# A gated cross-attention, expert and feed-forward kernel: the router's logits with the gate weights stationary, small loads on another queue, and zeros on TensorE at the start

**Trace summary.** The page is one execution under the profiler, slowest core; times in us unless marked ns, Lnnn a source line. Parts: engine busy times, 40 slices in busy tenths (PEclk is TensorE's granted clock), DMA queues, the critical chain, the costliest instruction groups (busy, mean ns, idle before and its releaser), DMA issues.

```text
span 588.2 us, 10219 instructions
## 1 busy us (share of the span) xinstructions
PE 561.5 (95%) x3116; PEld 477.4 (81%) x3116; DVE 445.2 (76%) x897; ACT 317.5 (54%) x694; POOL 312.6 (53%) x307
## 2 busy tenths in 40 slices
PE   6999999999999999997799999989999999888996
PEld 3788788888888888875699999879899999777885
DVE  3876488878887788658688888888899999956544
ACT  3855533434334343335677777757777777653432
POOL 4444375756657566304566666656677777630000
PEclk9997999999999999999899999999999999999998
DMA  7700231211222210000112222111111111010002
GB/s 225 297 1 1 77 112 62 79 69 49 89 65 78 66 50 27 0 11 18 37 60 82 79 80 80 62 55 55 54 55 54 54 54 50 23 37 19 0 1 71
DMA packets 24853, 35.82 MB, mean 61 GB/s; under 512 B 3100, under 2 KB 20060, under 8 KB 24572
## 3 DMA queue, kind: packets, MB, share of 16 engines
q1 hardware_dynamic: 24828, 35.51, 18.3%
HBM read 25.93 MB, written 1.18 MB: 46 GB/s over the span
## 4 chain that ended last, share of the span: by engine, by line
PE 88%; DVE 5%; ACT 3%; issue 1%; POOL 1%; DMA 1%; SPq 0%; DVEq 0%; POOLq 0%; ACTq 0%
PE bank L276 25%; PE bank L277 25%; PE bank L278 25%; PE bank L1383 5%; PE bank L1357 2%; PE bank L1340 2%; PE bank L1207 1%; PE bank L1319 1%; PE bank L1313 1%; ACT kraw L602 1%; DMA gates<-in_gates 1%; ACT A L610 1%; PE bank L1233 1%; PE bank L1185 0%; DVE qlo L1031 0%
## 5 line engine op out<-in xcount | busy, mean ns | idle before, releaser
L719 ACT ACTIVATE Pm<-bank,nbias,qsc 128x256 f32<-128x256 f32 x128 | 72.3, 582 | 46.0 <-DVE nbias L1045 46.0
L531 POOL TENSOR_TENSOR Pm<-Pm,prec 128x512 f32<-128x512 f32 x64 | 66.7, 1042 | 53.0 <-DVE nbias L1045 30.6
L657 ACT ACTIVATE hidhi<-hid 128x512 fp32r<-128x512 f32 x48 | 30.3, 632 | 117.4 <-DVE hid L961 98.1
L464 POOL TENSOR_TENSOR wlo<-wraw,whi 128x768 fp32r<-128x768 f32 x24 | 44.1, 1840 | 72.7 <-ACT whi L663 72.7
L957 DVE TENSOR_TENSOR act<-act,CE 128x512 f32<-128x512 f32 x48 | 65.2, 1358 | 19.0 <-ACT act L651 19.0
L276 PE MATMUL bank<-XThi,wlo 128*128 128x512 f32 x192 | 75.0, 390 | 0.0
L278 PE MATMUL bank<-XTlo,whi 128*128 128x512 f32 x192 | 74.7, 389 | 0.0
L277 PE MATMUL bank<-XThi,whi 128*128 128x512 f32 x192 | 74.7, 389 | 0.0
L1041 DVE TENSOR_REDUCE smax<-bank 128x2 f32<-128x512 f32 x64 | 43.8, 684 | 13.3 <-PE bank L278 13.3
L476 POOL TENSOR_TENSOR ksq<-kraw 128x512 f32 (+1 forms) x32 | 44.2, 1381 | 15.0 <-DVE kss L841 9.4
L523 POOL TENSOR_TENSOR qsc<-qss,mhalf 128x4 f32<-128x4 f32 x32 | 32.3, 1010 | 29.0 <-DVE qss L1037 29.0
(11 more groups left out here) (192 smaller groups left out, 1662.1 us busy)
## 6 DMA issues: line engine op xcount, KB each, us to landing
wraw<-in_moe SPq DMA_DIRECT2D x24, 384.0 KB, 3.0
wqraw<-in_wq SPq DMA_DIRECT2D x32, 128.0 KB, 2.1
phhi<-PHhi SPq DMA_DIRECT2D x32, 128.0 KB, 2.0
phlo<-PHlo SPq DMA_DIRECT2D x32, 128.0 KB, 2.1
CE<-combine SPq DMA_DIRECT2D x7, 512.0 KB
wo<-in_wo SPq DMA_DIRECT2D x1, 2048.0 KB, 13.7
wff<-in_wff SPq DMA_DIRECT2D x10, 192.0 KB, 2.6
x<-in_x SPq DMA_DIRECT2D x2, 512.0 KB, 5.9
```

Source lines behind the costliest of these rows:

```text
L464: nc.gpsimd.tensor_tensor(wlo[t][:], wraw[t][:], f32(whi[t][:]), ALU.subtract).then_inc(w_lo, 1)
L531: nc.gpsimd.tensor_tensor(pm, pm, prec[par][:, b, :].unsqueeze(2).broadcast_to([P, 2, SEQ]), ALU.mult).then_inc(s_norm, 1)
L719: act_(Pm[par][:, b, i, :], bank[4 + b][:, tile_cols(i, SEQ)], ACT.Exp, bias=nbias[:, b, i:i + 1], scale=qsc[par][:, 2 * b + i:2 * b + i + ...
```

**Timings so far.**

- median of 3 runs: 588.6 us (588.26 to 589.11)
- the profiled execution's own time: 590.03 us
- its span in the profile: 588.2 us
- TensorE (PE) matmul busy: 561.5 us, 95% of the span
- VectorE (DVE) busy: 445.2 us, 76%
- ScalarE (ACT) busy: 317.5 us, 54%
- GpSimd (POOL) busy: 312.6 us, 53%
- chain that ended last: PE 88%, DVE 5%, ACT 3%

**Reference program.**

```python
x = x + tanh(g_xattn[0]) * L0_xattn(layernorm(x), ctx)     # softmax(q k^T) over 256 context rows
x = x + tanh(g_ffn[0])   * L0_ffn(layernorm(x))            # 32 experts, router below
x = x + tanh(g_xattn[1]) * L1_xattn(layernorm(x), ctx)     # 16 heads, keys normalised (rmsnorm)
x = x + tanh(g_ffn[1])   * L1_ffn(layernorm(x))

# L0_ffn, x of 1024 tokens x 256
logits = x @ gate_weight.T                                 # 1024 x 32
probs = softmax(logits)
top_vals, top_idx = top_k(probs, 8)
renorm = top_vals / sum(top_vals)
num_keep = min(sum(cumsum(renorm) < 0.8) + 1, 8)
rw = top_vals * (arange(8) < num_keep);  rw = rw / sum(rw)
combine = sum(one_hot(top_idx, 32) * rw[..., None], axis=1)
for each expert e:
    g, u = split(x @ w_gate_up[e].T)
    acc += (silu(g) * u) @ w_down[e].T * combine[:, e]
```

**Patch.**

1. The logits are made with the gate weights stationary (high and low parts side by side, 64 columns) and 512 tokens moving, into rows 0 to 63 of a bank: rows 0 to 31 hold high x high plus high x low, rows 32 to 63 low x high. ScalarE copies them out (`lgT`), TensorE turns them back in eight transposes, and VectorE adds the two halves.
2. The last two tiles of key chunk 1 follow the second turning of x. The loop over key chunks 2 and 3 is unrolled, with the turnings of the logits after its second tile. The wait for all keys moves behind the turnings of the combine weights.
3. ScalarE splits the first expert tiles before it copies key chunk 1, GpSimd makes their low parts before its squares, and the squares of key chunks 0 to 3 have a buffer each. GpSimd waits for the combine weights between the second and the third of them; VectorE sums all four after its router work.
4. Four small loads go from the SyncE queue to ScalarE's, and ScalarE loads its table for Exp at the start.
5. TensorE runs nine products of zeros (bf16, 512 columns) before its first projection.

```diff
-        gwhi = place("gwhi", [P, KT, EXPERTS], F32R)
-        gwlo = place("gwlo", [P, KT, EXPERTS], F32R)
+        gws = place("gws", [P, KT, 2 * EXPERTS], F32R)
+        gwhi, gwlo = gws[:, :, 0:EXPERTS], gws[:, :, EXPERTS:2 * EXPERTS]
...
+        lgT = place("lgT", [2 * EXPERTS, TOK], at=o + 9728)
...
+        ksq0 = [place(f"ksq0{c}", [P, 4 * HD], at=lnat + 2048 * c) for c in range(4)]
...
@@ sync engine
-            sp.dma_start(cols[:, 0:TAIL], cols_d).then_inc(ld_small, 16)
-            sp.dma_start(cols[0:FFR, TAIL:NCOLS], tailg_d).then_inc(ld_small, 16)
-            sp.dma_start(cols[FFR:2 * FFR, TAIL:NCOLS], tailu_d).then_inc(ld_small, 16)
-            sp.dma_start(gates[:], gates_d.partition_broadcast(P)).then_inc(ld_small, 16)
@@ gpsimd
+            def first_squares(c):
+                pool.wait_ge(keys_out_ok, 8 * c + 1)
+                kv = kraw[:, 0, c * 512:(c + 1) * 512]
+                nc.gpsimd.tensor_tensor(ksq0[c][:], kv, kv, ALU.mult).then_inc(k_squared, 1)
+
+            for t in range(2):
+                split_low(t, t)
             pool.wait_ge(xt_tr, 4)
-            for c in range(4):
-                if c == 2:
-                    for t in range(2):
-                        split_low(t, t)
-                pool.wait_ge(keys_out_ok, 8 * c + 1)
-                key_squares(0, c, first=c == 0)
-                if c:
-                    key_scale(0, c - 1)
+            for c in range(2):
+                first_squares(c)
+            pool.wait_ge(comb_ok, 1)
+            for c in range(2, 4):
+                first_squares(c)
+            for c in range(3):
+                pool.wait_ge(k_sum_eps, c + 1)
+                key_scale(0, c)
@@ scalar
+            s.dma_start(cols[:, 0:TAIL], cols_d).then_inc(ld_small, 16)
+            s.dma_start(cols[0:FFR, TAIL:NCOLS], tailg_d).then_inc(ld_small, 16)
+            s.dma_start(cols[FFR:2 * FFR, TAIL:NCOLS], tailu_d).then_inc(ld_small, 16)
+            s.dma_start(gates[:], gates_d.partition_broadcast(P)).then_inc(ld_small, 16)
+            s.wait_ge(const, 2)
+            act_(table_out[:], ones[:], ACT.Exp).then_inc(exp_early, 1)
...
-            keys_out(1, range(4), 4)
-            xt_high(0, (0, 1), 0)
-            keys_out(1, range(4, TILES), 4)
-            xt_high(1, (2, 3), 1)
-
...
             for t in range(2):
                 split_first(t)
+            keys_out(1, range(4), 4)
+            xt_high(0, (0, 1), 0)
+            keys_out(1, range(4, 6), 4)
+            xt_high(1, (2, 3), 1)
+            keys_out(1, range(6, TILES), 4)
+            for h in range(2):
+                s.wait_ge(logits, h + 1)
+                act_(lgT[:, tile_cols(h, HALF)], bank[h][0:2 * EXPERTS, :], ACT.Copy).then_inc(lgT_out, 1)
+            keys_out(2, range(3), 4)
             s.wait_ge(lg_sub, 1)
             act_(lg[:], lg[:], ACT.Exp).then_inc(lg_exp, 1)
-            keys_out(2, range(TILES), 4)
+            keys_out(2, range(3, TILES), 4)
@@ vector
-            for c in range(2):
-                key_sums(0, c)
...
-            v.wait_ge(logits, TILES)
-            step(V.tensor_copy(lg[:].rearrange("p a b -> p (a b)"), bank[0][:, 0:TILES * EXPERTS]))
+            v.wait_ge(lg_tr, 2)
+            both = bank[0][:].rearrange("p (t s e) -> p t s e", s=2, e=EXPERTS)
+            step(V.tensor_copy(lg[:], both[:, :, 0, :]))
+            settle()
+            step(V.tensor_tensor(lg[:], both[:, :, 1, :], lg[:], ALU.add))
...
-            for c in range(2, 4):
-                key_sums(0, c)
+            for c in range(4):
+                key_sums(0, c, ksq0[c])
@@ tensor
+            pe.wait_ge(const, 3)
+            for i in range(9):
+                mm(bank[7][:], zeros[:, 0:P], zeros[:], start=True, stop=True)
...
-            key_tiles(1, range(4, TILES), 4)
+            key_tiles(1, range(4, 6), 4)
             pe.wait_ge(x_new, 4)
             xt_transpose(1, (2, 3), 1)
+            key_tiles(1, range(6, TILES), 4)
             pe.wait_ge(gate_split, 1)
-            for tt in range(TILES):
-                pe.wait_ge(xt_lo, 2 if tt < HTILES else 4)
+            for hh in range(2):
+                pe.wait_ge(xt_lo, 2 * hh + 2)
+                c = tile_cols(hh, HALF)
                 for kt in range(KT):
-                    ins = three(mm, bank[0][:, tile_cols(tt, EXPERTS)], XThi[:, kt, tile_cols(tt)], XTlo[:, kt, tile_cols(tt)],
-                                gwhi[:, kt, :], gwlo[:, kt, :], kt == 0, kt == KT - 1)
+                    mm(bank[hh][0:2 * EXPERTS, :], gws[:, kt, :], XThi[:, kt, c], start=kt == 0, stop=False, skip_group_check=True)
+                for kt in range(KT):
+                    ins = mm(bank[hh][0:EXPERTS, :], gwhi[:, kt, :], XTlo[:, kt, c], start=False, stop=kt == KT - 1, skip_group_check=True)
                 ins.then_inc(logits, 1)
-            with pe.Fori(2, 4) as ck:
-                key_tiles(ck, range(TILES), 4)
+            key_tiles(2, range(2), 4)
+            for hh in range(2):
+                pe.wait_ge(lgT_out, hh + 1)
+                for i in range(HTILES):
+                    t = hh * HTILES + i
+                    ins = tr(bank[0][:, t * 2 * EXPERTS:(t + 1) * 2 * EXPERTS], lgT[:, tile_cols(t)],
+                             ident[0:2 * EXPERTS, 0:2 * EXPERTS])
+                ins.then_inc(lg_tr, 1)
+            key_tiles(2, range(2, TILES), 4)
+            key_tiles(3, range(TILES), 4)
...
-            pe.wait_ge(keys_out_ok, 32)
             pe.wait_ge(combR_ok, 1)
...
                 ins.then_inc(comb_tr, 1)
+            pe.wait_ge(keys_out_ok, 32)
             gate_up(0, 0, 0, True)
```

More of the change, by code:

```diff
@@ L232, in flamingo @@
         ctx_wk_hi = sem("ctx_wk_hi"); ctx_wk_lo = sem("ctx_wk_lo"); keys_mm = sem("keys_mm"); keys_out_ok = sem("keys_out_ok")
-        gate_split = sem("gate_split"); logits = sem("logits"); lg_sub = sem("lg_sub"); lg_exp = sem("lg_exp")
+        gate_split = sem("gate_split"); lgT_out = sem("lgT_out"); lg_tr = sem("lg_tr"); logits = sem("logits"); lg_sub = sem("lg_sub"); lg_exp = sem("lg_exp")
         combR_ok = sem("combR_ok"); comb_ok = sem("comb_ok"); ce0_tr = sem("ce0_tr"); ce0_out = sem("ce0_out")
-        silu_early = sem("silu_early")
+        silu_early = sem("silu_early"); exp_early = sem("exp_early")
         comb_tr = sem("comb_tr"); combT_out = sem("combT_out"); comb_st = sem("comb_st"); ce_ld = sem("ce_ld")
@@ L834, in xt_low, with key_sums @@
                     V.tensor_tensor(XTlo[:, kt, c], bank[banks[kt]][:], f32(XThi[:, kt, c]), ALU.subtract).then_inc(xt_lo, 1)
-            def key_sums(m, c):
+            def key_sums(m, c, squares=ksq):
+                if squares is not ksq and c:
+                    v.wait_ge(k_sum_eps, c)
                 v.wait_ge(k_squared, m * 4 + c + 1)
-                V.tensor_reduce(kst[:], ksq[:].rearrange("p (h d) -> p h d", d=HD), AX.X, ALU.add).then_inc(k_summed, 1)
+                V.tensor_reduce(kst[:], squares[:].rearrange("p (h d) -> p h d", d=HD), AX.X, ALU.add).then_inc(k_summed, 1)
                 v.wait_ge(k_summed, m * 4 + c + 1)
@@ L886, in _ @@
             v.wait_ge(ld_gw, 16)
-            step(V.tensor_copy(gwhi[:], gwraw[:]))
+            step(V.tensor_copy(gwhi, gwraw[:]))
             settle()
-            V.tensor_tensor(gwlo[:], gwraw[:], f32(gwhi[:]), ALU.subtract).then_inc(gate_split, 1)
+            V.tensor_tensor(gwlo, gwraw[:], f32(gwhi), ALU.subtract).then_inc(gate_split, 1)
             for b in range(1, BATCH):
```

**Forecast.** TensorE was taken to bound the router. Router 8.2 us plus start 1.2 us gave 9.4 us saved, so 579.2 us, range 576.8 to 582.8; the expert loop only moves.

**Outcome.** Run time stayed within half a per cent, down by 0.47%.

The changed kernel takes 585.1 us (median of 9 runs, 584.25 to 588.53) against 588.4 us for the kernel before (9 runs, 587.61 to 590.08): a ratio of 0.9953, with a 95% interval of 0.9937 to 0.9968. It is faster by about 3 us, where 9.4 us were forecast. The profiled execution took 584.79 us, with a span of 583.0 us.

What follows compares the result with a forecast made beforehand.

Steps and rivals of the forecast that it cites:

- the router term: Router, between the last turning of x and that of the combine weights: 23.1 us shrinks to 14.6, 8.2 us gained after collision.
- the start: Kernel start: zeros make the first four projections fast, small loads no longer hold ACT and VectorE; 1.2 us gained.
- wide products keep the clock: Router on TensorE: assumed that dense wide products keep the clock, the small ones running when it fell.
- the eight turnings of the result: Router on TensorE: eight turnings of the wide logits products' result, put at 1.1 us by a row of the same form.
- the strongest way to the other side: Clock falls anyway in router or first expert tiles, copy and turning eat the gain, zeros delay start: about 590; slower 0.03.
- The vector chain: VectorE, logits to combine weights: 10.1 us before; one added step (0.45) about paid by quiet POOL; ends with the keys.
- The moment at which it starts: VectorE's router chain would start near 43.9 us, after two key tiles and both turnings, and end near 53.8.
- the overrun that was priced: Kernel start: nine zeros overrun the arrival of ctxT, taking some 0.5 us off the 1.7 us gain.

**Why the prediction got its size wrong: the router term held, the start gave nothing, and a stall of 3.0 us was not in the sum.**

The change was forecast to take 9.4 us off 588.6 us; it took off about 3 (median 585.1 against 588.4, ratio 0.9953, 0.9937 to 0.9968). The main cause of what was measured is two effects against each other. The wide logits products make the router some 7.5 us shorter. The same change lets GpSimd subtract at the moment at which VectorE normalises x for the last time, and TensorE's second turning of x comes 3.0 us late for it: with GpSimd's two subtractions moved behind the turning of x, and nothing else changed, the kernel took 581.5 us instead of 585.1. Of these 3.6 us the traces show 3.0 as the stall.

**The router (forecast 8.2 us): right.** The prediction priced the products and the turnings at full clock, and took it that wide products keep the clock. With the stall removed and the start put back as it was, so that only the router and the orders around it differ, the kernel took 581.14 us against 588.83, a gain of 7.7 us. In the profiles the stretch from the first turning of x to the expert loop was then 20.3 us (35.55 to 55.84) against 28.4 (35.33 to 63.75), 8.1 us shorter. One term was too large: the eight turnings of the result were put at 1.1 us, by a row of larger turnings, and took 0.64. What the prediction named as the strongest way to the other side, a clock that falls all the same, did not come: in all four profiles with wide products it was 1.00 through the router and through the first expert tiles, up to 100 us.

Putting the 48 small products back into the kernel without the stall brought it from 581.5 to 588.9 us, and the profiles split these 7.4 us. The 48 small products would take 5.3 us at the 0.11 us apart that they show at clock 1.00; the wide products and the turnings take 1.84 + 0.64 = 2.5 us: 2.8 us come from that. The rest is the clock. It fell to 0.50, 1.2 GHz of 2.4, 2.4 us into the small products (at 42.57 us), and stayed there for 10.0 us. It slowed the rest of the small products, which took 7.9 us in all, so 2.6 lost, and eleven key products behind them, which took 4.8 us instead of 2.5, so 2.3 lost. That makes 4.9 us for the clock and 7.7 for both, 0.3 more than the medians show. What the engine did before it fell was not rest: its row is busy for 8.00 of 8.00 us, with products of 32 columns back to back. Whether their few columns or the weight load that each of them brings matters for the clock, no run separates. The Trainium skill, "TensorE: Matmul & The Clock Gate", "What's actually happening", says that the default state is throttled and activity releases the throttle. This case agrees in that the clock is 1.00 through the router with products of 512 columns, and adds that a row of small products without a gap did not keep it there.

**The vector chain (it must keep up): right in its length.** From reading the logits to the combine weights it took 9.9 us (47.28 to 57.15), forecast with 9.9. One step more cost 0.46 us, and the scaling of the logits took 0.42 us instead of the 1.09 us it took before, when GpSimd squared keys beside it. TensorE went into the turning of the combine weights with no rest.

**The moment at which it starts: wrong, and this is the step that failed.** The prediction had VectorE's chain begin near 43.9 us, behind a second turning of x that waits for nothing: its sum has no term for a rest of TensorE there. Behind its two key tiles the turning could have started at 37.8 us. It starts at 40.94, and the chain begins at 47.28. The order on GpSimd had changed too: its subtractions for the first expert tiles, 3.63 us, had stood behind the turning and stand ahead of it now. They began at 37.01 us, VectorE's last two normalisations at 37.07, and those took 3.72 us, 1.89 and 1.91 us each, where the pair in the kernel before took 0.74. TensorE rested for 2.94 us. The prediction read the diff of GpSimd's order as GpSimd being quiet in the router, which it is, and did not ask beside which VectorE instruction the moved work now runs. With the subtractions moved back behind the turning, the pair took 0.74 us again and the second turning started 2.4 us behind the first instead of 5.4. The Trainium skill, "SBUF — State Buffer", "Who interferes with whom", states the rule: the second pair of VectorE's ports is GpSimd's only one, `tensor_scalar` from SBUF to SBUF can take both pairs, and whoever issues first holds the pair for the whole instruction. The traces agree: GpSimd was 0.06 us ahead, its two subtractions took 3.63 us, no longer than elsewhere (3.58 to 3.67), and VectorE ended 0.15 us after them. The same section says that an instruction with at most one SBUF input, outside the two-port modes, does not contend; here VectorE's split of x, one operand in PSUM, took 1.29 us beside GpSimd's subtraction and 1.28 us without it.

**The start (forecast 1.2 us): wrong.** The zeros did what was meant: the projections run 0.43 us apart from the first, and end at 8.7 us instead of 10.1, though they start 0.5 us later (5.13 against 4.64), the overrun that was priced. But block 1's first softmax waits for VectorE, and VectorE waits first for x. The prediction let block 1 follow the projections and the gates, with no term for x, and that step failed too. With the small loads back on SyncE's queue and the zeros kept, the gates came at 7.7 us and the keys were there at 9.7, and VectorE still stood 3.0 us until x landed at 12.6. With and without the zeros the kernel took 581.15 and 581.14 us. The trace of before had shown it, and in all seven profiles VectorE's first softmax step starts 1.0 us after its wait for x has ended:

```profile
12.76 0.75 DVE L816 BATCH_NORM_STATS2 stats<-x 128x6 f32<-128x256 f32 x2 [1.45 <-DMA x<-in_x]
...
13.77 1.29 DVE L856 TENSOR_REDUCE nmax<-bank 128x2 f32<-128x512 f32 x2
```

Moving the small loads did not bring x forward either. Issued 2.3 us earlier, x was 3.0 us longer under way, and the gates, on the other queue, 3.1 us longer. The Trainium skill, "DMA: Bandwidth & Descriptors", "Issuing engines are not separate DMA queues", says that transfers from different engines run on the same 16 DMA engines and interleave. That fits the longer flights. With the four small loads back on SyncE's queue, x took 5.8 us and the gates 3.8, as in the kernel before (5.9 and 3.9); which of the other loads x waits behind no run shows.

**The sum.** TensorE enters the expert loop with these products, first in the kernel before and then in the changed one:

```profile
63.75 0.48 PE L276 MATMUL bank<-XThi,wlo 128*128 128x512 f32 x1
```

```profile
58.80 0.48 PE L278 MATMUL bank<-XThi,wlo 128*128 128x512 f32 x1
```

The loop starts 4.95 us earlier. The first turning of x starts 0.2 us later (35.56 against 35.33), the second 3.1 us later than it could behind its two key tiles, and the rest up to the loop is 8.3 us shorter. From there the two kernels take 524.45 and 524.2 us, which makes the 5.2 us between the spans. The medians differ by 3.3 us. That the profiled execution of before is 1.6 us above its median and that of the changed kernel 0.3 us below its own accounts for the gap in numbers, but what makes them so was not found. By the medians alone, 7.7 us of gain less 3.6 us would be 4.1 and not 3.3; the kernel before itself had a median of 588.4 us in one round of runs and of 588.8 in the other.

**What to carry to other kernels.**

Where a change moves work to another time on GpSimd, look in the timeline at which VectorE instructions will run beside it, and whether TensorE waits for one of them: 3.6 us of subtraction nobody waits for turned 0.74 us on the critical path into 3.72. Price small matmuls with the clock behind them and not by their own length alone: here more than half of what they cost (4.9 of 7.7 us) was the clock, part of it in other products. Before speeding up one input of a wait, look when its other inputs arrive.

**What was not expected of the hardware.**

TensorE's clock fell to half while its row showed no gap: in the kernel before, 24 products of 32 columns start in a window of 5.2 us, busy 5.20, at clock 0.50. It happened in the same place in three of three profiles. Of the other executions only the time and the mean clock of the whole run are on record. In one round four of thirteen executions of the kernel before show 0.994 and took 586.7 to 586.9 us, the other nine 0.984 to 0.991 and 587.3 to 590.2 us. So the clock may be down for less time in some executions; no trace shows one of them.

The x load landed no earlier for being issued 2.3 us earlier (13.1 us against 12.8): its median flight grew from 5.9 to 8.9 us. With the small loads back on SyncE's queue x landed at 12.6 us; in three profiles with them on ScalarE's and the same start, at 12.0, 13.0 and 13.1. So its arrival varies by a microsecond from one execution to the next, and what the queue changes in it, if anything, is smaller than that.
